# One score limit for the whole problem, values stored once and wrapped in DRAM, layer norm by batch statistics in two chunks

**Trace summary.** How to read it: one execution, slowest core, us unless ns; L and a number is a source line. 1 busy time by engine, 2 the same in 40 slices (tenths; PEclk the granted TensorE clock), 3 DMA queues, 4 the chain that set the end, 5 groups by cost and what they waited for, 6 DMA issues and landing times. The chain is left out here.

```text
span 10618.3 us, 531157 instructions
## 1 busy us (share of the span) xinstructions
PE 10153.8 (96%) x215026; PEld 5337.7 (50%) x215026; DVE 10292.6 (97%) x11098; ACT 10130.7 (95%) x7127; POOL 6211.8 (59%) x3135
## 2 busy tenths in 40 slices
PE   6699999999899999999989999999998999999998
PEld 3355555555455555555545555555544555555555
DVE  8799999999999999999989999999998999999997
ACT  5699999999899999999989999999998999999996
POOL 4366666666456666666646666666654666666663
PEclk9799999999999999999999999999999999999999
DMA  8311111111211111111121111111111111111113
GB/s 265 104 40 39 38 39 40 39 38 39 76 35 39 38 40 40 38 38 40 40 71 39 38 40 40 39 38 40 40 55 55 38 40 40 38 38 40 40 38 92
DMA packets 326849, 531.76 MB, mean 50 GB/s; under 512 B 40035, under 2 KB 282218, under 8 KB 319978
## 3 DMA queue, kind: packets, MB, share of 16 engines
q1 hardware_dynamic: 326762, 530.47, 15.0%
HBM read 437.44 MB, written 92.87 MB: 50 GB/s over the span
## 5 line engine op out<-in xcount | busy, mean ns | idle before, releaser
L755 DVE TENSOR_TENSOR arena<-scores,arena 128x832 f32<-128x832 f32 x10240 | 9725.5, 1017 | 103.4 <-PE scores L680 38.8
L832 POOL TENSOR_TENSOR arena<-arena 128x832 f32<-128x832 f32 x3072 | 6094.0, 1984 | 4132.6 <-ACT arena L812 4132.6
L806 ACT ACTIVATE arena<-arena 128x2496 f32<-128x2496 f32 (+1 forms) x3584 | 7770.2, 2183 | 63.0 <-DVE arena L755 42.8
L680 PE MATMUL scores<-queries,keys 75*32 75x512 bf16 (+1 forms) x106496 | 7042.6, 340 | 124.4 <-ACT arena L812 79.8
L701 PE MATMUL acc<-arena,values 128*9 128x208 f32 x106496 | 7007.4, 339 | 3.4 <-ACT arena L806 2.3
L680 PEld LDWEIGHTS scores<-queries,keys 75*32 75x32 bf16 x106496 | 2436.2, 95 | 2844.6 <-DVE arena L755 1250.9
L701 PEld LDWEIGHTS acc<-arena,values 128*9 128x9 f32 x106496 | 2632.3, 90 | 2009.0 <-ACT arena L806 266.6
L812 ACT ACTIVATE arena<-scores 128x832 f32<-128x832 f32 x3072 | 2615.7, 851 | 22.6 <-PE scores L680 21.9
L657 PE MATMUL scores<-ident,nat 128*128 128x128 f32 x384 | 64.2, 342 | 182.5 <-ACT nat L790 97.0
L744 DVE COPY attended_sb<-acc 105x208 f32<-105x208 f32 x512 | 187.0, 365 | 13.8 <-PE acc L701 13.8
L234 POOL TENSOR_TENSOR arena<-nat,arena 128x1024 bf16<-128x1024 f32 x52 | 110.8, 2131 | 144.0 <-ACT arena L316 144.0
(11 more groups left out here) (79 smaller groups left out, 757.6 us busy)
## 6 DMA issues: line engine op xcount, KB each, us to landing
keys<-qk_pieces SPq DMA_DIRECT2D x1536, 156.0 KB
queries<-qk_pieces SPq DMA_DIRECT2D x1536, 39.0 KB
values<-values SPq DMA_DIRECT2D x512, 117.0 KB, 4.9
qk_pieces<-arena SPq DMA_DIRECT2D x13, 3072.0 KB, 14.9
attended<-attended_sb SPq DMA_DIRECT2D x2048, 7.3 KB
values<-arena SPq DMA_DIRECT2D x26, 1152.0 KB, 7.1
nat<-in_adj SPq DMA_DIRECT2D x16, 1663.5 KB, 17.6
arena<-attended SPq DMA_DIRECT2D x26, 576.0 KB, 4.2
```

Source lines behind the costliest of these rows:

```text
L680: last = nc.tensor.matmul(scores[QR * c:QR * (c + 1), path.slot(t), a:a + w], keys[b][:, t * P + QR * c:t * P + QR * (c + 1)], queries[b][ ...
L755: nc.vector.tensor_tensor(xd[:, path.buffer(b, t), :], scores[:, path.slot(t), 0:W], bias[:, t, :], ALU.add).then_inc(biased, 1)
L806: nc.scalar.activation(e, e, ACT.Exp).then_inc(exped, 1)
L832: nc.gpsimd.tensor_tensor(e[:, :], e[:, :], bias[:, t, :], ALU.mult).then_inc(factored, 1)
```

**Old kernel.**

- time, median of 3 runs: 10620.28 us (10618.99 to 10620.83)
- profiled execution: its time: 10620.12 us
- its span: 10618.3 us
- busy in it: TensorE, VectorE, ScalarE, GpSimd: 10153.8, 10292.6, 10130.7, 6211.8 us
- first turned tile of the preparation begins: 37.86 us
- the pair loop's last value copy begins: 260.59 us
- loading of the norms issued: 284.86 us
- attention block begins (first memset): 314.32 us
- first bias add of the attention: 388.33 us
- VectorE, TensorE, ScalarE busy in 100 to 200 us: 94.71, 72.26, 70.60 us

**Task.**

```python
h = jnp.maximum(_layernorm(x, axis=-1), 0.0)
scale = d ** (-0.5)
q = (h @ Wq.T).reshape(d, n, 8)      # k and v in the same way
a = jnp.einsum('dnh,dmh->dnm', q, k) * scale
a = a + adj + adj
a = jax.nn.softmax(a, axis=2)
out = jnp.einsum('dnm,dmh->dnh', a, v).reshape(n, 8 * d)
x = x + out @ Wo.T
```

**Change tried.** The shift for each query row becomes one limit for the whole problem, applied as the bias operand of the exponentials; it is made from running maxima and minima of the leading bf16 pieces (`high`, `low`) instead of squares and sums of every row. The three shift rows of the queries are zeros in the fast path and are no longer loaded. Values are stored once, into the second half of the DRAM buffer; during the first part of attention a DRAM-to-DRAM copy for each pair of batches writes the first half. The layer norm uses bn_stats and bn_aggr, for the first four tiles ahead of the other 22; GpSimd normalises the 22. The copy of the values out of PSUM moves from VectorE to ScalarE, which no longer squares.

```diff
--- before.py
+++ after.py
...
+ROUNDING = 1.02
+LIMIT = 220
...
-    sq_all = carve(NT * P).rearrange("p (t c) -> p t c", c=P)
...
+    high, low = (carve(2 * H * 2 * P // 2, bf16).rearrange("p (m h a g) -> p m h a g", m=2, h=H, a=2) for _ in range(2))
...
+    span = nat[1][:, H * P:2 * H * P].bitcast(bf16).rearrange("p (m h g) -> p m h g", m=2, h=H)
+    size = nat[0][:, 0:2 * H * P].rearrange("p (m h g) -> p m h g", m=2, h=H)
+    norms = nat[1][:, 2 * H * P:2 * H * P + 2 * P].rearrange("p (m g) -> p m g", m=2)
...
+    EARLY = 4
+    chunks = [(0, EARLY), (EARLY, NT)]
...
+            def load_x(first, last, loaded):
+                sp.dma_start(x_pairs[:, first:last],
+                             x[first * 2 * P:last * 2 * P, :].rearrange("(q p a) c -> p q a c", p=P, a=2)
+                             ).then_inc(loaded, 16)
+            def load_w(m):
+                sp.dma_start(w_raw[m], (wq, wk, wv)[m].rearrange("(g h) c -> g h c", h=H)).then_inc(w_loaded[m], 16)
+            load_x(0, EARLY // 2, x_loaded[0])
+            load_w(0)
+            load_w(1)
+            load_x(EARLY // 2, PAIRS - 1, x_loaded[1])
...
-                         x[(NT - 2) * P:N - 1, :].rearrange("(p a) c -> p a c", a=2)).then_inc(x_loaded, 16)
-            sp.dma_start(x_pairs[P - 1:P, PAIRS - 1, 0], x[N - 1:N, :]).then_inc(x_loaded, 16)
-            for m, w in enumerate((wq, wk, wv)):
-                sp.dma_start(w_raw[m], w.rearrange("(g h) c -> g h c", h=H)).then_inc(w_loaded, 16)
+                         x[(NT - 2) * P:N - 1, :].rearrange("(p a) c -> p a c", a=2)).then_inc(x_loaded[1], 16)
+            sp.dma_start(x_pairs[P - 1:P, PAIRS - 1, 0], x[N - 1:N, :]).then_inc(x_loaded[1], 16)
+            load_w(2)
...
-                sp.wait_ge(normed[0], pair * 2 + 2 + START)
...
-                sp.dma_start(norm_rows[bass.ds(pair * P, P), :],
-                             norm[b][:, 0, :, :].rearrange("p a g -> p (a g)")).then_inc(stored[b], 16)
...
-                sp.dma_start(v_d[0:P, bass.ds(pair * (2 * P * VC) + VC, 2 * P * VC)], v_room[b]).then_inc(v_stored[b], 16)
...
-            sp.dma_start(o_d[:, N * P:FLAT], small[0:VC, 256:256 + P]).then_inc(pad_stored, 16)
+            sp.dma_start(o_d[:, N * P:FLAT], small[0:VC, 384:384 + P]).then_inc(pad_stored, 16)
             for b in range(2):
-                sp.wait_ge(stored[b], 32 * len(range(b, PAIRS, 2)) + START)
-                sp.wait_ge(v_stored[b], 32 * len(range(b, PAIRS, 2)) + START)
-            sp.dma_start(shift[:, :], qnorm_d[0:N * D].rearrange("(d n) -> d n", n=N)).then_inc(norms_loaded, 16)
-            for s, piece in enumerate((piece_a, piece_b, piece_c)):
-                sp.wait_ge(shift_piece, s + 1)
-                sp.dma_start(shift_d[s, 0:N * D].rearrange("(d n) -> d n", n=N), piece).then_inc(shift_stored, 16)
-            sp.dma_start(shift_d[:, N * D:FLAT], small[0:SPLIT, 384:384 + P // 2].bitcast(bf16)).then_inc(shift_stored, 16)
-            sp.wait_ge(shift_stored, 64)
+                sp.wait_ge(stored[b], 16 * len(range(b, PAIRS, 2)) + START)
+                sp.wait_ge(v_stored[b], 16 * len(range(b, PAIRS, 2)) + START)
...
         @block.gpsimd
         def _(pool):
-            nc.gpsimd.memset(small[:, 256:384], 1.0)
-            nc.gpsimd.memset(small[:, 384:512], 0.0).then_inc(filled, 1)
...
+            nc.gpsimd.memset(small[:, 384:384 + P], 1.0).then_inc(filled, 1)
+            for room in v_room:
+                nc.gpsimd.memset(room, 1.0).then_inc(filled, 1)
+            pool.wait_ge(inv_ready, 2)
+            for t in range(EARLY, NT):
+                nc.gpsimd.tensor_scalar(x_all[:, t, :], x_all[:, t, :], mean[:, t:t + 1], inv[:, t:t + 1],
+                                        ALU.subtract, ALU.mult).then_inc(normal, 1)
...
         @block.tensor
...
-            pe.wait_ge(w_loaded, 48)
             for m in range(3):
+                pe.wait_ge(w_loaded[m], 16)
...
-                        pe.wait_ge(squared[m], i + START)
...
         @block.scalar
         def _(act):
-            act.wait_ge(var_ready, 1)
-            nc.scalar.activation(root, var, ACT.Sqrt).then_inc(root_ready, 1)
-            for m in range(3):
+            def take_root(n):
+                first, last = chunks[n]
+                act.wait_ge(var_ready, n + 1)
+                nc.scalar.activation(root[:, first:last], var[:, first:last], ACT.Sqrt).then_inc(root_ready, 1)
+            def copy_weights(m):
...
+            take_root(0)
+            copy_weights(0)
+            copy_weights(1)
+            take_root(1)
+            copy_weights(2)
...
-                    act.wait_ge(stored[b], before * 32 + START)
+                    act.wait_ge(stored[b], before * 16 + START)
+                    act.wait_ge(ranged, i + 1)
...
-                        scale = SCALE if m == 0 else 1.0
...
-                                             scale=scale).then_inc(first_piece[m], 1)
-                        act.wait_ge(normed[m], i + START)
-                        nc.scalar.activation(square[m], src, ACT.Square, scale=scale).then_inc(squared[m], 1)
+                                             scale=SCALE if m == 0 else 1.0).then_inc(first_piece[m], 1)
+                    act.wait_ge(projected[2], i + 1 + START)
+                    act.wait_ge(v_stored[b], before * 16 + START)
+                    nc.scalar.copy(v_out[b][:, :, a, 0:H],
+                                   flatp[:, 4 * BANK:6 * BANK].rearrange("p (h r) -> p r h", r=P)).then_inc(v_ready, 1)
...
+            act.wait_ge(filled, 3)
...
-            act.wait_ge(clamped, 1)
-            nc.scalar.activation(shift[:, :], shift[:, :], ACT.Sqrt).then_inc(shift_root, 1)
+            act.wait_ge(bounded, 1)
+            nc.scalar.activation(keep, bound, ACT.Sqrt).then_inc(limit_root, 1)
...
         @block.vector
...
-            nc.vector.memset(top, 0.0)
-            nc.vector.memset(v_room[0], 1.0)
-            link(nc.vector.memset(acc[:, :, :], 0.0))
-            dve.wait_ge(x_loaded, 48)
-            link(nc.vector.reduce_sum(mean, x_all, axis=AX.X))
-            link(nc.vector.tensor_scalar(mean, mean, 1.0 / D, None, ALU.mult))
-            link(nc.vector.tensor_tensor(x_all, x_all, mean.unsqueeze(2).to_broadcast([P, NT, P]), ALU.subtract))
-            link(nc.vector.tensor_tensor(sq_all, x_all, x_all, ALU.mult))
-            link(nc.vector.reduce_sum(var, sq_all, axis=AX.X))
-            nc.vector.tensor_scalar(var, var, 1.0 / D, EPS, ALU.mult, ALU.add).then_inc(var_ready, 1)
-            dve.wait_ge(var_ready, 1)
-            nc.vector.memset(v_room[1], 1.0)
-            dve.wait_ge(root_ready, 1)
-            link(nc.vector.reciprocal(inv, root))
-            link(nc.vector.tensor_tensor(half, var, inv, ALU.mult))
-            link(nc.vector.tensor_tensor(half, half, root, ALU.add))
-            link(nc.vector.tensor_scalar(half, half, 0.5, None, ALU.mult))
-            link(nc.vector.reciprocal(inv, half))
-            link(nc.vector.tensor_tensor(x_all, x_all, inv.unsqueeze(2).to_broadcast([P, NT, P]), ALU.mult))
+            nc.vector.memset(high, 0.0)
+            link(nc.vector.memset(low, 0.0))
+            def deviations(n):
+                first, last = chunks[n]
+                part = lambda v: v[:, first:last]
+                dve.wait_ge(x_loaded[n], (16, 48)[n])
+                for t in range(first, last):
+                    ins = nc.vector.bn_stats(stats[:, t, :], x_all[:, t, :])
+                link(ins)
+                for t in range(first, last):
+                    ins = nc.vector.bn_aggr(moments[:, t, :], stats[:, t, :])
+                link(ins)
+                nc.vector.tensor_scalar(part(var), part(var), EPS, None, ALU.add).then_inc(var_ready, 1)
+                dve.wait_ge(var_ready, n + 1)
+                dve.wait_ge(root_ready, n + 1)
+                link(nc.vector.reciprocal(part(inv), part(root)))
+                link(nc.vector.tensor_tensor(part(half), part(var), part(inv), ALU.mult))
+                link(nc.vector.tensor_tensor(part(half), part(half), part(root), ALU.add))
+                link(nc.vector.tensor_scalar(part(half), part(half), 0.5, None, ALU.mult))
+                nc.vector.reciprocal(part(inv), part(half)).then_inc(inv_ready, 1)
+                dve.wait_ge(inv_ready, n + 1)
...
+                dve.wait_ge(normal, i + 1)
...
-                        dve.wait_ge(squared[m], i + 1 + START)
...
-                        dve.wait_ge(stored[b], before * 32 + START)
-                        nc.vector.reduce_sum(norm[b][:, m, a, :], square[m].rearrange("p (h g) -> p g h", g=P),
-                                             axis=AX.X).then_inc(normed[m], 1)
-                    dve.wait_ge(projected[2], i + 1 + START)
-                    dve.wait_ge(v_stored[b], before * 32 + START)
-                    nc.vector.tensor_copy(v_out[b][:, :, a, 0:H],
```

(135 more changed lines are left out.)

**Predicted.** VectorE's adds (9725.5 of 10618.3 us) fill the unchanged attention; VectorE and DMA limit the preparation, the only source of gain. 39 + 11 + 27 - 3 = 74 us saved gave 10546 us, 8 in 10 between 10524 and 10570.

**Outcome.** Change in run time: +21.2%.

The changed kernel takes 12872.85 us (median of 4 runs, 12870.57 to 12886.48) against 10619.64 us: 1.2125 times as long, 95% interval 1.211 to 1.214. The profiled execution has a span of 12868.5 us.

A forecast was written before the change was run, and what follows sets the result against it.

The forecast's parts named there:

- Nothing from the attention, as every add, exponential and matmul stays.: In the 512 attention batches after about 388 us: one small load fewer per batch, transfers not limiting, so no gain expected.
- 39 us from the pair loop: In the preparation loop over pairs of tiles: 13.9 us a pair in place of 16.9, saving 39 us over 13 pairs.
- The transfers did shrink as forecast: In the preparation loop: values stored once (1.18 MB, about 2.9 us less) and no norm store, leaving DMA about 13.7 us a pair.
- the 14 us a pair for VectorE: In the preparation loop: without two reductions, value copy and maximum, with two range updates, VectorE needs at most about 14 us.
- 11 us from the earlier start: Ahead of the preparation loop: with four tiles normalised first, the first turned tile starts about 11 us before 37.9 us.
- 27 us from the missing shift pieces: Behind the preparation loop: a short reduction replaces loading norms and making three shift pieces (284.9 to 314.3 us), 27 us less.
- About 3 us lost by the wrap: At the attention's start: the first batch load waits for a wrap copy behind four adjacency loads, about 3 us lost.
- The general path: In attention, if the new limit passed 34: a maxima pass and six more adds per batch, ending near 40,800 us; slower 0.03.
- the 74 that were forecast: Whole kernel: the summed gain, 39 + 11 + 27 - 3 = 74 us, 0.7%.

**Why the prediction was wrong.**

**Main cause.** The kernel became 2253 us slower, and 1818.6 us of that came because TensorE's attention loop came to lie elsewhere in TensorE's program. The change took 11 instructions out of the preparation ahead of it.
**Nothing from the attention, as every add, exponential and matmul stays.** This was the step that failed, twice: it put at nothing a part that cost 2284.1 us (1818.6 for the code and 465.5 for the exponentials). It counted instructions and transfers of the attention, and not what operand an exponential takes or where the code lies. Beside the code, each exponential got a column as bias where it had a constant: 95 ns more on 851 and 92 on 2183 in the changed kernel, 105 and 102 with the stops gone. ScalarE had been as busy as VectorE (both 383.2 of 385.7 us), so it became the pacemaker (37.00 of 37.00 us between two stops). The column alone, holding zeros, slowed the old kernel by 468.2 us; taking it out of the changed one with its code back in place gained 465.5 us.

The whole is 12872.85 less 10618.9, +2253.9 us: -30.2 for the rest of the change, +465.5 for the operand, +1818.6 for the code. The parts come from one chain of runs, each with one cost less, so they must add up; in the old kernel the same two costs alone came to 468.2 and 2002.3 us.

**39 us from the pair loop.** It gave nothing. A pair took 17.07 us after 16.9 before, where 13.9 was forecast. The transfers did shrink as forecast, and the DMA engines were no longer full (busy share 0.81 in 100 to 200 us), but VectorE took their place: busy 100.00 of 100 us. The mis-sized term is the 14 us a pair for VectorE. A range update (a running maximum or minimum) was put at 2.2 us and took 2.14 us in the middle of the loop. The clip of the next tile (the maximum with zero that follows the layer norm) had taken 0.23 us and took 2.14 us; with two clips in a pair that is 3.8 us more. GpSimd's subtraction took 3.08 us where it had been 2.13. The rows of the kernel before, where the clip fell between two subtractions of GpSimd:

```profile
209.12 2.13 POOL L234 TENSOR_TENSOR arena<-nat,arena 128x1024 bf16<-128x1024 f32 x1 [0.84 <-ACT arena L316]
...
212.15 0.23 DVE L360 TENSOR_SCALAR arena<-arena 128x128 f32 x1 [0.61 <-DVE arena L388]
```

In the changed kernel the clip began beside GpSimd's two subtractions and ended just after them: the clip ran from 149.84 to 151.98 us, the subtractions from 145.73 to 151.89. While GpSimd was only normalising tiles, which has one tensor input, an update took 1.19 us (two in 2.38 us from 33.11 us). That the two engines hold each other up is read from these durations; no run took one of them away.

**11 us from the earlier start.** The first turned tile began at 19.42 us in place of 37.86, and the first projection at 24.49 us in place of 39.02, 14.5 us earlier. But GpSimd then normalised 22 tiles for 21.41 us and filled the constant rows of the keys, and VectorE waited 16.36 us for GpSimd's first subtraction. From the first projection to the end of the loop the changed kernel took 9.8 us more (24.49 to 257.7, against 39.02 to 262.4).

**27 us from the missing shift pieces.** Right in mechanism and low in size: from the last work of the loop to the attention block passed 18 us (257.8 to 275.8) where it had been 52 (262.4 to 314.3), a gain of 34 us.

**About 3 us lost by the wrap, the copy that writes the first half of the values' DRAM buffer.** The first batch load was issued 17.6 us after the wrap (282.30 to 299.94), and from the start of the block to the first bias add passed 79.6 us where it had been 74.0: 5.6 us lost. Ahead of the attention block 38.5 us had been gained (14.5 - 9.8 + 33.8), so the first bias add came 32.9 us earlier.

**The general path.** The path with an extra pass for maxima was named as the way to a slower kernel. It was not taken; the exponentials and GpSimd's products of the fast path are in the trace. Without the code and the operand the whole change is worth 30.2 us of the 74 that were forecast.

**What to carry to other kernels.**

Where a long loop is unrolled on TensorE, look at the instruction queue on the profile's page: here 2304 packets, 9 in every turn of a loop of 1749 instructions, and 1356.0 us of "issue" waits at the jump back meant that code was loaded in every turn, and 11 instructions ahead of the loop caused or cured that. Before blaming or praising a change, put the loop back in its old place with idle instructions and time it again.

On ScalarE a bias in a column cost 92 to 105 ns more than a constant on each instruction; where ScalarE has no slack, put the value elsewhere, for instance into the rows of the contraction that the kernel before used for its shifts (not tried here). And before counting on a VectorE instruction's length, look at what GpSimd does at the same time: here the same clip took 0.23 us between GpSimd's subtractions and 2.14 us beside them.

**What the runs showed of the hardware.**

- TensorE's loop of 1749 instructions ran in one place without code being loaded in its turns (71 packets of code in the whole run, none from 500 to 2800 us) and with 9 packets of 16 KB in every turn in another, 11 instructions earlier; the cost was 7.3 to 8.1 us a jump back, 16 to 19% on top of the time without it.
- Of the 9 packets two came while TensorE stood still at the jump back, with four instructions run between them; seven came while it worked, and its matmuls had no "issue" wait in those 40.9 us.
- In the 7 us with a stop of TensorE and the work after it the granted clock was 0.51, where it was 1.00 before and after.
- A column of zeros as bias lengthened an exponential of 832 elements from 851 to 956 ns, and the long ones from 2183 to 2286 ns on average; the kernel took 468.2 us more.
- VectorE's clip of 128 x 128 values took 0.23 us or 2.14 us; the long ones stand beside GpSimd's subtractions and end about 0.1 us after them.
